# Features laid out by group, and the first layer's weights as two arrays

### Which function is being tuned?

```python
def _L0_gnn_ref(x, adjacency, W_q, b_q, W_k, b_k, W_v, b_v, w_g, b_g):
    Q = (x @ W_q + b_q).reshape(B, N, H, hd)          # H = 8 heads of 32
    K = (x @ W_k + b_k).reshape(B, N, H, hd)
    V = (x @ W_v + b_v).reshape(B, N, H, hd)
    scores = jnp.einsum('bihd,bjhd->bhij', Q, K) / jnp.sqrt(jnp.float32(hd))
    a = x @ w_g[:D]
    c = x @ w_g[D:]
    scores = scores + (a[:, :, None] + c[:, None, :] + b_g + jnp.log(adjacency + EPS))[:, None, :, :]
    attn = jax.nn.softmax(scores, axis=-1)
    return jnp.einsum('bhij,bjhd->bihd', attn, V).reshape(B, N, D) + x

x = _L0_gnn_ref(x, adj, ...)    # 8-head attention, biased by adjacency
x = _L1_gnn_ref(x, adj, ...)    # one-head masked attention, @ Wc, residual, layer norm
x = _L2_gnn_ref(x, adj, ...)    # projection, additive attention, residual
x = _L3_gnn_ref(x, adj, ...)    # 8-head attention, @ Wo, residual, layer norm
```

### What does the change do?

Three layouts in memory.

The features' array gets the group as its first axis. Each partition's part of one group, `[C, G, P]`, was two pieces of 1 KB (one for each chunk) and is now one piece of 2 KB. The first layer's weights `w0_in` (770 numbers for each chunk) become two arrays with SBUF tiles of their own. The value weights were two pieces of 1,032 bytes for each partition and are now one of 2,064; the query and key weights were two pieces of 2 KB and are now one of 4 KB. Bytes, order of issue and all work on the engines stay. The later use of the weight tile as `prob` goes to the tile `w0qk`, which it fills.

```diff
-    GROUPS = xT_in.shape[2] // G
+    GROUPS = xT_in.shape[0]
...
-        w0 = sb("w0", [P, C, 3 * D + 2])
+        W0v, w0qk = sb("w0v", [P, C, D + 2]), sb("w0qk", [P, C, 2 * D])
...
-        W0q, W0k, W0v = w0[:, :, 0:D], w0[:, :, D:2 * D], w0[:, :, 2 * D:3 * D + 2]
+        W0q, W0k = w0qk[:, :, 0:D], w0qk[:, :, D:2 * D]
...
-        prob, probT = ([room(w, q) for q in range(GROUPS)] for w in (w0, w1))
+        prob, probT = ([room(w, q) for q in range(GROUPS)] for w in (w0qk, w1))
...
-            load(xT[0][:, :, :, :], xT_in[:, :, part(0), :], xT_loaded[0])
-            load(w0[:, :, 2 * D:3 * D + 2], w0_in[:, :, 2 * D:3 * D + 2], w0_loaded["V"])
-            load(w0[:, :, 0:2 * D], w0_in[:, :, 0:2 * D], w0_loaded["QK"])
-            load(xT[1][:, :, :, :], xT_in[:, :, part(1), :], xT_loaded[1])
+            load(xT[0][:, :, :, :], xT_in[0], xT_loaded[0])
+            load(W0v[:, :, :], w0v_in, w0_loaded["V"])
+            load(w0qk[:, :, :], w0qk_in, w0_loaded["QK"])
+            load(xT[1][:, :, :, :], xT_in[1], xT_loaded[1])
...
-        "w0_in": rows_of(w(0, "W_q"), w(0, "W_k"), w(0, "W_v"), w(0, "w_g").reshape(2, D).T),
+        "w0v_in": rows_of(w(0, "W_v"), w(0, "w_g").reshape(2, D).T),
+        "w0qk_in": rows_of(w(0, "W_q"), w(0, "W_k")),
...
-            xT_in=np.ascontiguousarray(x.reshape(own, P, C, P).transpose(3, 2, 0, 1)),
+            xT_in=np.ascontiguousarray(x.reshape(own // G, G, P, C, P).transpose(0, 4, 3, 1, 2)),
```

More of the change, by code:

```diff
@@ L134, in turn, with gnn_kernel @@
         return self.rings[ring].index((st, q, n))
-def gnn_kernel(nc, xT_in, adjT_in, adj_in, w0_in, w1_in, w2_in, w3_in, columns_in, spread_in, out):
+def gnn_kernel(nc, xT_in, adjT_in, adj_in, w0v_in, w0qk_in, w1_in, w2_in, w3_in, columns_in, spread_in, out):
     fp32, fp32r = mybir.dt.float32, mybir.dt.float32r
     ALU, ACT, AX = mybir.AluOpType, mybir.ActivationFunctionType, mybir.AxisListType
-    GROUPS = xT_in.shape[2] // G
+    GROUPS = xT_in.shape[0]
     LAST = GROUPS - 1
@@ L288, in _ @@
             part = lambda q: slice(q * G, (q + 1) * G)
-            load(xT[0][:, :, :, :], xT_in[:, :, part(0), :], xT_loaded[0])
-            load(w0[:, :, 2 * D:3 * D + 2], w0_in[:, :, 2 * D:3 * D + 2], w0_loaded["V"])
-            load(w0[:, :, 0:2 * D], w0_in[:, :, 0:2 * D], w0_loaded["QK"])
-            load(xT[1][:, :, :, :], xT_in[:, :, part(1), :], xT_loaded[1])
+            load(xT[0][:, :, :, :], xT_in[0], xT_loaded[0])
+            load(W0v[:, :, :], w0v_in, w0_loaded["V"])
+            load(w0qk[:, :, :], w0qk_in, w0_loaded["QK"])
+            load(xT[1][:, :, :, :], xT_in[1], xT_loaded[1])
             load(adjT[0][:, :, :], adjT_in[:, part(0), :], adjT_loaded[0])
             load(w1[:, :, :], w1_in, w1_loaded)
-            load(xT[2][:, :, :, :], xT_in[:, :, part(2), :], xT_loaded[2])
+            load(xT[2][:, :, :, :], xT_in[2], xT_loaded[2])
             load(adjT[1][:, :, :], adjT_in[:, part(1), :], adjT_loaded[1])
             load(adj[0][:, :, :], adj_in[:, part(0), :], adj_loaded[0])
-            load(xT[3][:, :, :, :], xT_in[:, :, part(3), :], xT_loaded[3])
+            load(xT[3][:, :, :, :], xT_in[3], xT_loaded[3])
             load(w2[:, :, :], w2_in, w2_loaded)
@@ L418, in _ @@
                     gate.wait_ge(w0_loaded["V" if n == 0 else "QK"], 16)
-                    src = (W0v, W0q, W0k)[n]
+                    src = (W0v[:, :, :], W0q, W0k)[n]
                     start(act(W0_split["VQK"[n]][0][:, :, :], src, ACT.Copy)).then_inc(done[kind], 1)
@@ L953 @@
     nc = bass.Bass("TRN2", target_bir_lowering=False)
-    names = ["xT_in", "adjT_in", "adj_in", "w0_in", "w1_in", "w2_in", "w3_in", "columns_in", "spread_in"]
+    names = ["xT_in", "adjT_in", "adj_in", "w0v_in", "w0qk_in", "w1_in", "w2_in", "w3_in", "columns_in", "spread_in"]
     args = [nc.dram_tensor(n, per_core[0][n].shape, mybir.dt.float32, kind="ExternalInput").ap() for n in names]
```

### What does the profiler show before the change?

One profiled execution on the slowest core, in us unless ns is written; L12 is line 12 of the kernel. 1 busy time (PEld: TensorE's weight loads), 2 busy tenths in 40 slices (PEclk: granted clock), 3 DMA queues, 4 the chain that ended last, 5 costly groups with the idle time before them and its releaser, 6 DMA issues.

```text
span 151.3 us, 4247 instructions; the slowest of 8 cores (148.5 to 151.3 us)
## 1 busy us (share of the span) xinstructions
PE 135.7 (90%) x1632; PEld 125.1 (83%) x1632; DVE 111.5 (74%) x299; ACT 102.7 (68%) x340; POOL 60.4 (40%) x100
## 2 busy tenths in 40 slices
PE   5969969999899999999999999999899999897810
PEld 5959959998788999899978899999888998796700
DVE  4043047069759979879999787919998999999983
ACT  3155978979779567645967888998695685941320
POOL 1304439889920332702673481601705401403300
PEclk9986999999999999999999999999999999999995
DMA  2798795000000000000000000000000001000111
GB/s 60 170 276 213 183 355 208 2 4 4 4 0 4 0 4 0 0 6 0 0 4 0 0 2 4 0 0 4 0 4 2 0 4 69 4 0 11 65 69 69
DMA packets 4244, 6.84 MB, mean 45 GB/s; under 512 B 512, under 2 KB 3072, under 8 KB 4096
## 3 DMA queue, kind: packets, MB, share of 16 engines
q1 hardware_dynamic: 4080, 6.56, 14.9%
q10 hardware_dynamic: 144, 0.02, 0.1%
HBM read 5.52 MB, written 1.05 MB: 43 GB/s over the span
## 4 chain that ended last, share of the span: by engine, by line
PE 33%; DVE 31%; POOL 11%; DMA 8%; issue 5%; SPq 4%; ACT 4%; DVEq 0%; POOLq 0%
PE psum L705 26%; DMA xT<-xT_in 8%; PE psum L708 8%; SPq L286 4%; DVE pT L558 4%; DVE negmax L546 3%; POOL far L365 3%; DVE inverseT L574 3%; DVE row L633 2%; DVE row L641 2%; DVE outT L576 2%; POOL loT L334 2%; DVE stats L608 2%; DVE turned L571 1%; DVE row L629 1%
## 5 line engine op out<-in xcount | busy, mean ns | idle before, releaser
L461 ACT ACTIVATE expS<-psum,negmax 128x128 f32<-128x128 f32 x128 | 35.9, 399 | 6.7 <-DVE negmax L546 6.5
L546 DVE TENSOR_REDUCE negmax<-psum 128x4 f32<-128x512 f32 x32 | 20.6, 681 | 14.8 <-PE psum L705 14.8
L334 POOL TENSOR_TENSOR loT<-xT,hiT 128x256 fp32r<-128x256 f32 x24 | 17.8, 763 | 26.1 <-ACT hiT L413 26.1
L558 DVE SCALAR_TENSOR_TENSOR pT<-adjT,psum 128x512 f32<-128x512 f32 x32 | 21.1, 679 | 4.4 <-PE psum L708 4.3
L708 PE MATMUL psum<-ident,expS 128*128 128x128 f32 x128 | 18.1, 277 | 0.4 <-ACT expS L461 0.4
L387 POOL TENSOR_TENSOR loT<-outT,hiT 128x256 fp32r<-128x256 f32 x8 | 5.8, 736 | 25.2 <-ACT hiT L502 25.2
L708 PEld LDWEIGHTS psum<-ident,expS 128*128 128x128 f32 x128 | 14.0, 141 | 2.0 <-ACT expS L461 0.6
L413 ACT ACTIVATE hiT<-xT 128x256 fp32r<-128x256 f32 x24 | 9.8, 420 | 5.4 <-DMA xT<-xT_in 4.3
L362 POOL TENSOR_TENSOR xT<-xT,outT 128x256 f32<-128x256 f32 x8 | 5.8, 735 | 18.6 <-DVE outT L576 18.6
L705 PE MATMUL psum<-pT,v 128*32 128x128 f32 x256 | 10.1, 276 | 1.0 <-DVE pT L558 1.0
L705 PE MATMUL psum<-pT,picks 128*32 128x128 f32 x256 | 10.0, 273 | 0.0
(11 more groups left out here) (176 smaller groups left out, 392.3 us busy)
## 6 DMA issues: line engine op xcount, KB each, us to landing
xT<-xT_in SPq DMA_DIRECT2D x4, 256.0 KB, 8.6
w<-w_in SPq DMA_DIRECT2D x2, 512.0 KB, 10.0
w<-w_in SPq DMA_DIRECT2D x1, 1024.0 KB, 10.8
w<-w_in SPq DMA_DIRECT2D x1, 769.0 KB, 9.2
out<-row SPq DMA_DIRECT2D x3, 256.0 KB, 2.4
adjT<-adjT_in SPq DMA_DIRECT2D x4, 128.0 KB, 10.9
adj<-adj_in SPq DMA_DIRECT2D x4, 128.0 KB, 10.8
w<-w_in SPq DMA_DIRECT2D x1, 258.0 KB, 5.8
```

Of the source, the lines that this page charges most:

```text
L334: start(eng.tensor_tensor(loT[q][:, n], xT[q][:, n], hiT[q][:, n].bitcast(fp32), ALU.subtract))\
L461: last = start(act(expS[:, t % EXPS, m, :], tiles[:, n, m // G, m % G, :], ACT.Exp, bias=negmax[:, n, m:m + 1]))
L546: start(eng.reduce_max(negmax[:, n, :], tiles[:, n].rearrange("p c g j -> p (c g) j"), axis=AX.X, negate=True)).then_inc(done[kind], 1)
L558: start(eng.scalar_tensor_tensor(out=pT[:, t % OUTS].rearrange("p c g i -> p c (g i)"), in0=merged(adjT[q][:, :, :]), scalar=least, in1=ps ...
```

### What were the times without the change?

| what | value |
|---|---|
| measured time, median of 3 runs | 152.12 us (151.94 to 152.97) |
| the profiled execution's span, slowest core | 151.3 us |
| busy: TensorE, weight load, VectorE, ScalarE, GpSimd | 90%, 83%, 74%, 68%, 40% |
| chain that ended last | TensorE 33%, VectorE 31%, GpSimd 11%, DMA 8% |
| features' loads | 4 of 256 KB, median 8.6 us from issue to landing |
| value weights' load | 258 KB, 5.8 us from issue to landing |
| packets of the load queue | 4080, with 6.56 MB |

### Did it help?

Faster: a run takes 0.72% less time than it did.

The changed kernel takes 151.4 us (151.02 to 151.63, 8 runs) against 152.29 us; the medians differ by 0.9 us. The ratio of runs timed together is 0.9928, 95% interval 0.9902 to 0.9954, or about 1.1 us. The forecast was 2.1 us. In the profiles the slowest core's span is 149.5 us against 151.3 us before, and the mean span of the 8 cores falls from 149.8 to 148.7 us.

What follows compares the result with a forecast made beforehand. The prediction took input loads to bound the first 20 us. Sooner query weights (1.3 us) and less low clock (1.0 us) gave 2.3 us at 14 us, of which 2.1 was kept: 150.0 us, range 148.5 to 151.4.

Steps and rivals of the forecast that it cites:

- the sign: Whole kernel: predicted faster; chances 0.68 faster by over 1%, 0.28 within 1%, 0.04 slower by over 1%.
- half as many pieces, each twice as large, go faster: Input loads: small pieces leave engines unfilled; 256 KB falls from 1.6 to 1.2 us, the 512 KB load gains 0.5 us.
- value weights 0.8 us sooner, query weights 1.3: Opening loads: the value weights land 0.8 us sooner and the query weights 1.3 us sooner.
- The fourth features: Load of the fourth feature group, in the chain that ends last: landing 2.5 us sooner than at 19.83 us.
- 1.3 us at the query product, and 1.0 us from the clock, 2.3 us at 14 us: TensorE's start: 1.3 us from sooner query weights plus 1.0 us from less low clock, summing to 2.3 us at 14 us.
- the low clock should mostly go, 1.0 us: After TensorE's idle time before the value product: the low clock, costing 1.7 us, mostly goes, gaining 1.0 us.
- nearly all of it should reach the end: Behind 14 us: fixed order on a TensorE busy 90% of the span, so 2.1 of 2.3 us is kept.
- The rival: Early loads bound by bytes gain little; low clock moves later, costs another 1.7 us: about 153.5 us; no separate chance given.

### Why was the prediction right in its sign and wrong in its size?

The prediction said 150.0 us, from 148.5 to 151.4, by a gain of 2.1 us. It had the sign right, and the measured 151.4 us is at its edge with half the gain (1.1 us by the ratio 0.9928). That the sign came out is in part luck: it was argued from the size of the pieces, and what paid was another property of the same layouts.

**The main cause of the measured outcome.** Before, a load of features gathered its pieces out of rows 8 KB apart, and from 3 to 5 us the queues moved 123 GB/s (mean of the 8 cores). With each load of features an unbroken stretch they moved 223 GB/s, and the value weights' high part starts 2.05 us sooner. With the features' layout alone changed it was 221 GB/s and 1.96 us, and the kernel gained 0.6 us by the mean span of the 8 cores; with the weights' arrays alone, 129 GB/s, 0.60 us and 0.1 us at the end. Only 0.44 us of the 2.05 reaches the first value product, because this product then waits for the warm-up, for a small bias result that follows it, and for the low part of the value weights behind that in VectorE's line. With VectorE's small bias result put behind the low part of the value weights, and nothing else, the changed kernel took 150.66 us, ratio 0.9859: another 0.9 us by the mean span (148.93 to 148.03 us, not timed together), 0.5 us at the first maximum in the profiled executions. The same move in the kernel before brought nothing (ratio 1.0019). So of the 1.0 us that was missing, half or more stood behind that step.

**Step "half as many pieces, each twice as large, go faster": wrong mechanism.** The prediction read 165 GB/s in a stretch with many 1 KB pieces and 282 GB/s in one with larger pieces as an effect of piece size. It had mixed up two things that change together. A kernel with unbroken arrays but two pieces a partition, 4080 packets as before, kept the gain (ratio 0.9932, value weights at 5.67 us). A kernel with one piece a partition, 3312 packets, but with the pieces apart in memory, lost it (ratio 1.0036, value weights at 7.35 us). What counts is where the features' pieces lie in memory, not how many there are for each partition. For the value weights it mattered little: gathered from rows of 3,080 bytes, behind unbroken features, their high part started at 5.53 us against 5.44. So it stays open whether it is any gap between pieces that costs, or the 8 KB between the features' rows; no run pads these rows to another distance. The Trainium skill (DMA: Bandwidth & Descriptors, "Latency and other measured facts") reports copies that get slower when rows lie a large power of two apart, and advises to pad the pitch or to lay tiles out contiguously. The trace agrees with its advice (160 GB/s from 3 to 5 us with 2 KB of features every 8 KB, 223 unbroken), at a far smaller distance than the 512 KiB and more of its figures.

**Step "value weights 0.8 us sooner, query weights 1.3": too small.** Their high parts start 2.05 and 1.75 us sooner. The fourth features, forecast 2.5 us sooner, were waited for on one core before (1.05 us) and on none after, so this term had little to give beyond that core.

**Step "1.3 us at the query product, and 1.0 us from the clock, 2.3 us at 14 us": failed, the decisive one.** It took what a load gains for what its first user gains, and left out what else stood in front of that user. The trace of before had it, on the core that the prediction read (4):

```profile
6.97 0.98 PE L705 MATMUL psum<-columns 128*128 128x2 f32 x8
...
7.99 0.16 DVE L683 TENSOR_SCALAR r<-psum 128x1 f32<-128x1 f32 x1 [4.29 <-PE psum L705]
8.23 0.69 DVE L536 TENSOR_TENSOR W0v_lo<-w,W0v_hi 128x516 fp32r<-128x516 f32 x1
```

The bias products behind the warm-up ended at 7.95 us and VectorE took their result `r` at 7.99; the low part of the value weights, behind `r` in its line, started at 8.23. The next bound was 0.2 to 0.3 us away, so no more than a few tenths could come through at the value product. Measured: 0.44 us at the first value product, 0.82 at the query product in place of 1.3, and 1.18 at the second layer's weights (13.6 us) in place of 2.3; between the last two lie 0.36 us, where the clock was to give 1.0.

**Step "the low clock should mostly go, 1.0 us": half right, and worth less.** TensorE's idle time before the value product fell from 1.62 to 1.05 us (means). Seven of 8 cores had first-layer products at the low pace before (0.63 us for a pair instead of 0.40), three after; the mean granted clock from 6 to 16 us rose from 0.83 to 0.94. But in the changed kernel the three cores with the low pace reached the first maximum at 18.98 us on average, the other five at 18.93. Four of these five had a slower warm-up, whose bias products ended at 8.14 us or later, and so started late. Only core 4, with neither, was there at 18.11 us, and it had the shortest span (147.2 us). The slowest core still had a granted clock of 0.63 from 9.2 to 13.8 us, a mean of its two levels, 1.2 and 2.4 GHz.

**Step "nearly all of it should reach the end": right.** The first maximum (about 19 us) comes 0.97 us sooner and the time falls 1.1 us. The rival, a low clock that moves later and costs a further 1.7 us, didn't occur: on the slowest core the lower level came sooner (about 0.5 from 9.8 to 13.2 us, where the slowest core before had 0.50 from 10.4 to 13.8), and no longer.

### What carries over to other kernels?

When a load is made faster, read in the same trace what else its first user waits for and how far behind the load it is: the gain ends at the next bound, here a warm-up and one small instruction ahead in VectorE's line. For loads that open a kernel, try laying out in memory what one load reads as one unbroken stretch: here that paid for the features, whose rows lay 8 KB apart, and hardly for the value weights. Test piece count and placement apart, since a new layout changes both. With 8 cores compare means over all cores, not the slowest core of each profile. When the profile names a releaser that the instruction doesn't read, look at what else ended just before.

### What did the runs show that wasn't expected?

- Issue of the first load took SyncE 0.63 us for 1 KB pieces apart in memory, 0.43 us for the same pieces in an unbroken array, and 0.39 us for one piece a partition apart in memory; none of that set the time.
- The same warm-up ended between 6.74 and 8.33 us on the 8 cores of the changed kernel. The last identity products of the warm-up, from 3.8 us on, took 2.19 us on core 4 and 3.41 us on core 0. The Trainium skill (TensorE: Matmul & The Clock Gate, "What's actually happening") says that the number of slow first products differs from run to run; the trace shows such a difference between the cores of one execution.
- The record of the granted clock misses this. With 8 warm-up products instead of 12, core 2 ran pairs of first-layer products in 0.63 us, the low pace, while the granted clock was given as 1.00 (its upper level, 2.4 GHz) from 9.2 to 13.8 us. The low pace is read from the products' own length:

```profile
9.20:13.80 4.60, 4.60 (x22) 4.33 (x21) 1.95 (x4) 2.71 (x8) 1.62 (x2) 1.00 0.98 263
```

With 4.60 us busy it finished 22 products there, as the slowest core before finished 23 at a granted 0.63; core 4 of the changed kernel finished 30 in 3.83 us of busy time at 1.00.
